# A non-local attention block: rests of pairs first in late ticks, phi cast on another engine, and one query block per image transposed wholly on TensorE

### What does this kernel compute?

```python
# x: (8, 256, 48, 48) f32; w1, w2, w3: (128, 256); w4: (256, 128); biases b1..b4
x_theta = conv1x1(x, w1, b1).reshape(B, -1, 128)     # (8, 2304, 128)
x_phi   = conv1x1(x, w2, b2).reshape(B, 128, -1)     # (8, 128, 2304)
x_g     = conv1x1(x, w3, b3).reshape(B, -1, 128)     # (8, 2304, 128)
att = softmax(einsum('bnc,bcm->bnm', x_theta, x_phi), axis=-1)   # (8, 2304, 2304)
y = einsum('bnm,bmc->bnc', att, x_g).reshape(B, 128, 48, 48)
return x + conv1x1(y, w4, b4)
```

### What does the change do?

It does three things. In ticks 7, 9 and 11 VectorE takes the rest of a pair ahead of the scores of the tick and no longer after them (from tick 13 on there are no scores, so the order against the other work hardly changes). In step 4 the six casts of phi for the next image are ScalarE's, issued at the same ticks; the six of the prologue stay with VectorE. In step 0 of every image TensorE transposes all 9 pairs of the third query block and no longer 6, and the square transposes of `late`, its store to `p_rows` and the four loads back are left out in that step (8 of 48). The other five steps of each image keep them.

```diff
+    REST_FIRST = 7
...
+        def near_before(g_step):
+            return LATE_PAIR * g_step + (PAIRS - LATE_PAIR) * firsts(g_step)
+        def late_before(g_step):
+            return g_step - firsts(g_step)
+        def near_pairs(s):
+            return PAIRS if s == 0 else LATE_PAIR
...
 # SyncE
-                fetch_late(STEPS * n + s, s)
+                if s > 0:
+                    fetch_late(STEPS * n + s, s)
...
-                if has_next(s, last):
+                if has_next(s, last) and s + 1 < STEPS:
                     send_late(STEPS * n + s + 1)
...
 # TensorE
-                    if t % PAIR == 0 and t < LATE_BLOCK:
+                    if t % PAIR == 0 and t // PAIR < near_pairs(s):
                         k = t // PAIR
                         if k >= TURNED:
                             pe.wait_ge(lo_ready, PAIRS * g_step + k - TURNED + 1)
                         elif not first:
-                            pe.wait_ge(lo_ready, PAIRS * (g_step - 1) + LATE_PAIR + k - TURNED + 1)
+                            pe.wait_ge(lo_ready, PAIRS * (g_step - 1) + near_pairs((s - 1) % STEPS) + k - TURNED + 1)
...
 # ScalarE
+            def round_phi(n, c, dubs_before):
+                cols = slice(c * COLS, (c + 1) * COLS)
+                act.wait_ge(phi_staged, STEPS * n + c + 1)
+                act.wait_ge(scores_ready, dubs_before + (GROUP - 1) * DUBS + c // 2 + 1)
+                nc.scalar.activation(phi_hi[:, cols], phi[:, cols], ACT.Copy).then_inc(phi_rounded if c < HALF else phi2_rounded, 1)
...
+                    if s == SPLIT_STEP and not last:
+                        for c in PHI_AT.get(t, ()):
+                            round_phi(n + 1, c, STEP_DUBS * (g_step + 1))
...
 # VectorE
+                    if t % PAIR == 1 and t >= REST_FIRST:
+                        rest_of_probs(g_step, s, t // PAIR)
                     if has_next(s, last):
...
                         for d in DUBS_AT.get(t, ()):
                             scores(STEP_DUBS * (g_step + 1), (s + 1) % STEPS, d)
...
-                    if t % PAIR == 1:
+                    if t % PAIR == 1 and t < REST_FIRST:
                         rest_of_probs(g_step, s, t // PAIR)
...
-                    if t == LATE_SPAN and has_next(s, last):
+                    if t == LATE_SPAN and has_next(s, last) and s + 1 < STEPS:
                         turn_late(g_step + 1, s + 1)
-                    if t == 2 and first:
-                        turn_late(0, 0)
...
-                    if s == SPLIT_STEP and not last:
-                        for c in PHI_AT.get(t, ()):
-                            split_phi(n + 1, c)
```

More of the change, by code:

```diff
@@ L80, in nonlocal_block @@
     LATE_THETA = 3
+    REST_FIRST = 7
     T_SUM, T_YT, T_TURN, T_HI, T_LO, T_OUT, T_STORE = 2, LAG, 8, 9, 10, (T_PROJ + 1, T_PROJ + 4), 1
     PHI_AT = {8: (0,), 10: (1,), 12: (2,), 14: (3,), 16: (4,), 17: (5,)}
+    assert all(t > UNITS + c for t in PHI_AT for c in PHI_AT[t])
     HALF = STEPS // 2
@@ L259, in ring_turned, with firsts @@
             return tensor[:, k % RING, MOVED, :, :, :].rearrange("p r j a -> p j r a")
+        def firsts(g_step):
+            return (g_step + STEPS - 1) // STEPS
+        def near_before(g_step):
[4 more added lines that the diff above has]
+            return PAIRS if s == 0 else LATE_PAIR
         def late_pair(s, k):
@@ L270, in turned_pair @@
         def turned_pair(steps_before, k):
-            return ps_t[:, (LATE_PAIR * steps_before + k) % TURNED, 0:PAIR * MID].rearrange("p (j r a) -> p j r a", j=PAIR, r=QUADS)
+            return ps_t[:, (near_before(steps_before) + k) % TURNED, 0:PAIR * MID].rearrange("p (j r a) -> p j r a", j=PAIR, r=QUADS)
         def ring_block(tensor, t):
@@ L320, in send_late @@
             def send_late(steps_before):
-                sp.wait_ge(late_turned, steps_before + 1)
-                if steps_before:
-                    sp.wait_ge(late_back, 16 * QUADS * steps_before)
+                sp.wait_ge(late_turned, late_before(steps_before) + 1)
+                if late_before(steps_before):
+                    sp.wait_ge(late_back, 16 * QUADS * late_before(steps_before))
                 sp.dma_start(p_rows, late[:, :, :, :]).then_inc(late_sent, 16)
             def fetch_late(steps_before, s):
-                sp.wait_ge(late_sent, 16 * (steps_before + 1))
+                sp.wait_ge(late_sent, 16 * (late_before(steps_before) + 1))
                 run_cols = SPAN * QUAD
@@ L378, in _ @@
             move_both(0, 0)
-            send_late(0)
             def step(n, s, first=False, last=False):
@@ L611, in step @@
                         for j in range(PAIR):
-                            last_mm = nc.tensor.transpose(ps_t[:, (LATE_PAIR * g_step + k) % TURNED, j * MID:(j + 1) * MID],
+                            last_mm = nc.tensor.transpose(ps_t[:, (near_before(g_step) + k) % TURNED, j * MID:(j + 1) * MID],
                                                           prob[:, s % 2, MOVED, (t + j) * MID:(t + j + 1) * MID], ident[:, :])
@@ L756, in step @@
                     if t % PAIR == 0:
-                        if k < LATE_PAIR:
-                            act.wait_ge(turned, LATE_PAIR * g_step + k + 1)
+                        if k < near_pairs(s):
+                            act.wait_ge(turned, near_before(g_step) + k + 1)
                             nc.scalar.activation(ring_turned(pt_hi, k), turned_pair(g_step, k), ACT.Copy).then_inc(hi_ready, 1)
@@ L762, in step @@
                             if k == LATE_PAIR:
-                                act.wait_ge(late_back, 16 * QUADS * (g_step + 1))
+                                act.wait_ge(late_back, 16 * QUADS * (late_before(g_step) + 1))
                             nc.scalar.activation(ring_late(pt_hi, k), late_pair(s, k), ACT.Copy).then_inc(hi_ready, 1)
@@ L812, in rest_of_g, with split_phi @@
                                                op0=ALU.add, op1=ALU.subtract).then_inc(g_staged, 1)
-            def split_phi(n, c):
+            def split_phi(c):
                 cols = slice(c * COLS, (c + 1) * COLS)
-                dve.wait_ge(phi_staged, STEPS * n + c + 1)
+                dve.wait_ge(phi_staged, c + 1)
                 nc.vector.tensor_copy(phi_hi[:, cols], phi[:, cols]).then_inc(phi_rounded if c < HALF else phi2_rounded, 1)
-                if n == 0 and c < HALF:
-                    dve.wait_ge(phi_rounded, HALF * n + c + 1)
+                if c < HALF:
+                    dve.wait_ge(phi_rounded, c + 1)
                     nc.vector.tensor_tensor(phi_lo[:, cols], phi[:, cols], phi_hi[:, cols].bitcast(F32),
@@ L850, in rest_of_probs @@
                 dve.wait_ge(hi_ready, PAIRS * steps_before + k + 1)
-                if k >= LATE_PAIR:
+                if k >= near_pairs(s):
                     nc.vector.tensor_tensor(ring_late(pt_lo, k), late_pair(s, k), ring_late(pt_hi, k).bitcast(F32),
@@ L868, in turn_late @@
                 dve.wait_ge(probs_ready, GROUP * PARTS * steps_before + MOVED * PARTS + 1)
-                if steps_before:
-                    dve.wait_ge(late_sent, 16 * steps_before)
+                if late_before(steps_before):
+                    dve.wait_ge(late_sent, 16 * late_before(steps_before))
                 nc.vector.transpose(late[:, :, :, :].rearrange("p b t a -> p t b a"),
@@ L899, in _ @@
                     theta_chunk(0, c, prologue=True)
-                    split_phi(0, c)
+                    split_phi(c)
                 else:
-                    split_phi(0, c)
+                    split_phi(c)
                     if c < STEPS - 1:
```

### What does the profiler show before the change?

The page is one execution under the profiler, slowest core; times in us unless marked ns, Lnnn a source line. Parts: engine busy times, 40 slices in busy tenths (PEclk is TensorE's granted clock), DMA queues, the critical chain, the costliest instruction groups (busy, mean ns, idle before and its releaser), DMA issues.

```text
span 1304.2 us, 23089 instructions
## 1 busy us (share of the span) xinstructions
PE 1246.4 (96%) x7344; PEld 1201.6 (92%) x7344; DVE 1094.6 (84%) x2314; ACT 908.2 (70%) x2024; POOL 806.1 (62%) x616
## 2 busy tenths in 40 slices
PE   7799999999999999999999999999999999999996
PEld 7699999999989998999999999899998999998995
DVE  6788888878988899788888988889888888888894
ACT  4477667767767676777776767677676767677674
POOL 2267575676666766566666666567674775745454
PEclk9899999999999999999999999999999999999999
DMA  4657758766487755975569567586676776666755
GB/s 149 197 158 206 206 158 224 195 205 189 139 246 211 204 153 156 273 206 160 170 178 280 166 171 195 174 245 178 179 209 178 213 196 182 203 197 176 188 137 142
DMA packets 169238, 247.53 MB, mean 190 GB/s; under 512 B 26784, under 2 KB 107680, under 8 KB 169120
## 3 DMA queue, kind: packets, MB, share of 16 engines
q1 hardware_dynamic: 141536, 205.61, 57.0%
q10 hardware_dynamic: 27584, 40.46, 10.0%
HBM read 76.09 MB, written 56.62 MB: 102 GB/s over the span
## 4 chain that ended last, share of the span: by engine, by line
PE 56%; DVE 17%; SPq 8%; POOL 6%; DMA 5%; ACT 4%; issue 4%; ACTq 0%
PE ps_s L486 9%; PE ps_s L488 9%; PE ps_s L487 9%; DVE quads L862 8%; PE ps_y L486 7%; PE ps_y L488 6%; PE ps_y L487 6%; DVE prob L829 6%; SPq L312 4%; PE ps_s L494 4%; DMA xc<-x 4%; POOL pt_lo L463 3%; PE ps_t L612 2%; SPq L303 2%; ACT prob L686 2%
## 5 line engine op out<-in xcount | busy, mean ns | idle before, releaser
L463 POOL TENSOR_TENSOR pt_lo<-prob,pt_hi 128x512 fp32r<-128x512 f32 x432 | 558.9, 1297 | 326.4 <-ACT pt_hi L768 325.8
L829 DVE TENSOR_SCALAR_CACHE_REDUCE prob<-ps_s 128x768 f32<-128x768 f32 x432 | 406.5, 948 | 93.0 <-PE ps_s L488 54.1
L686 ACT ACTIVATE prob<-prob,neg_max 128x768 f32<-128x768 f32 x432 | 401.8, 930 | 37.2 <-DVE neg_max L835 34.6
L486 PE MATMUL ps_y<-pt_hi,g 128*128 128x384 f32 x864 | 326.3, 378 | 28.4 <-POOL pt_lo L463 13.8
L768 ACT ACTIVATE pt_hi<-prob 128x512 fp32r<-128x512 f32 x432 | 271.9, 629 | 115.4 <-DMA prob<-quads 90.8
L486 PE MATMUL ps_s<-phi_hi,th_hi 128*128 128x384 f32 x864 | 301.0, 348 | 13.0 <-DVE prob L829 11.7
L488 PE MATMUL ps_y<-pt_hi,g 128*128 128x384 f32 x864 | 295.2, 342 | 0.0
L487 PE MATMUL ps_y<-pt_lo,g 128*128 128x384 f32 x864 | 294.9, 341 | 0.0
L487 PE MATMUL ps_s<-phi_lo,th_hi 128*128 128x384 f32 x864 | 292.2, 338 | 0.0
L488 PE MATMUL ps_s<-phi_hi,th_lo 128*128 128x384 f32 x864 | 291.7, 338 | 0.0
L862 DVE STREAM_TRANSPOSE quads<-prob 128x768 f32<-128x768 f32 x288 | 268.8, 958 | 0.4 <-ACT prob L686 0.4
(11 more groups left out here) (93 smaller groups left out, 1527.2 us busy)
## 6 DMA issues: line engine op xcount, KB each, us to landing
prob<-quads SPq DMA_DIRECT2D x384, 144.0 KB, 3.2
prob<-quads SPq DMA_DIRECT2D x480, 72.0 KB, 2.1
prob<-quads ACTq DMA_DIRECT2D x288, 72.0 KB, 3.2
xc<-x SPq DMA_DIRECT2D x48, 384.0 KB, 6.2
g_rows<-g_stage SPq DMA_DIRECT2D x48, 384.0 KB, 4.2
g<-g_rows SPq DMA_DIRECT2D x48, 384.0 KB, 7.5
p_rows<-late SPq DMA_DIRECT2D x48, 384.0 KB, 4.7
prob<-p_rows SPq DMA_DIRECT2D x192, 96.0 KB, 2.5
```

Of the source, the lines that this page charges most:

```text
L463: nc.gpsimd.tensor_tensor(ring_moved(pt_lo, k), moved_pair(s, k), ring_moved(pt_hi, k).bitcast(F32), ALU.subtract).then_inc(lo0_ready, 1)
L486: nc.tensor.matmul(dst, w_pair[0], x_pair[0], start=begin, stop=False)
L686: nc.scalar.activation(prob[:, s % 2, q, cols], prob[:, s % 2, q, cols], ACT.Exp, bias=neg_max[:, s % 2, q:q + 1], accum_out=part_sum[:, s ...
L829: nc.vector.tensor_scalar(prob[:, s % 2, q, part * 2 * UNIT:(part + 1) * 2 * UNIT].rearrange("p (u c) -> p u c", u=2), ps_s[:, at:at + 2, ...
```

### How long did it take before?

| what | value |
| --- | --- |
| median of 3 runs | 1307.36 us (1305.08 to 1310.01) |
| the profiled execution's own time | 1306.0 us |
| its span in the trace | 1304.2 us |
| TensorE (PE) matmul busy | 1246.4 us, 96% |
| VectorE (DVE) busy | 1094.6 us, 84% |
| ScalarE (ACT) busy | 908.2 us, 70% |
| GpSimd (POOL) busy | 806.1 us, 62% |
| DMA | 247.53 MB, mean 190 GB/s |

### Faster or slower?

New time over old: 1.0035, so close to no change.

The changed kernel takes 1310.97 us in the median (1307.95 to 1318.8), and the kernel before, measured beside it, 1307.41 us (1303.26 to 1310.33). The ratio is 1.0035 with a 95% interval of 1.0021 to 1.0049: 4.6 us slower by the ratio, 3.6 us by the two medians, where 1300 us was forecast.

A forecast was written before the change was run, and what follows sets the result against it. The prediction took TensorE to bound the kernel, with 1246.4 us of matmuls in a span of 1304.2 us. It summed 8 + 6 + 3 us won and 9.1 us paid to about 8 us less: 1300 us, range 1288 to 1311 us.

The forecast's parts named there:

- the way that the prediction named for a loss: Rests before copies: VectorE idles for pt_hi, score banks free late, copy waits +12 us, 1320 us; over 0.5% slower: 0.17.
- TensorE bounds the kernel, and only its waits can be won back: Whole span: TensorE idles 57.8 of 1304.2 us, some 37 us in three waits; shorter VectorE or ScalarE alone gives nothing.
- The transposes cost 9.1 us: First step of each image: 48 more transposes on full TensorE, 0.19 us each, add about 9.1 us.
- Rests first win about 6 us: Ticks 7, 9, 11: about 6 of 11.7 us waited for VectorE's rests won; copies pushed back about 0.4 us.
- The casts on ScalarE win 8 of the 13.8 us waited for GpSimd, and some of the wait for copies: Step 4: GpSimd's queue no longer waits for VectorE's casts; 8 of 13.8 us won, plus some of the copies' 11.7 us.
- Less DMA traffic wins 3 us: Around each image's first step: less DMA traffic gives perhaps 3 us.

### Why was the prediction wrong?

The forecast was 1300 us, 8 us faster. The changed kernel took 1310.97 us against 1307.41 us, a ratio of 1.0035 (1.0021 to 1.0049). The time lies just inside the stated range of 1288 to 1311 us, but on the other side of the kernel before, and not by the way that the prediction named for a loss.

**The main cause.** Two parts of the change cost time, and the third won less than they cost. Alone, the added transposes made the kernel 0.28% slower (0.13 to 0.43%, about 3.7 us) and the rests ahead of the scores 0.21% slower (0.07 to 0.36%, about 2.7 us); the casts of phi on ScalarE alone moved it by -0.05% (-0.2 to +0.1%). With either the transposes or the rests taken out of the changed kernel, it took the time of before (ratios 0.9997 and 1.0002). An estimate: if the three prices simply add up, +3.4 us for the transposes, +2.5 us for the rests and -2.0 us for the casts meet all six of these ratios to within 1.3 us, where each is known to within some 2 us.

**TensorE bounds the kernel, and only its waits can be won back: right.** VectorE's busy time fell by 22.8 us, and the kernel became slower.

**The transposes cost 9.1 us: the right sign, twice too much.** The price was taken from busy time, 0.19 us a transpose, and busy times of matmuls overlap. Counted from start to start in full stretches, a pair adds 0.22 us, so 24 pairs add 5.3 us; the same number of transposes read by nobody cost 0.42% (0.25 to 0.59%, 5.5 us). The first step of an image, with three pairs more, went from a level of 25.44 us to 25.97 us, by 0.53 us. The Trainium skill, in "TensorE: Matmul & The Clock Gate", section "Step-by-step: what each phase is for", says that the drain of one matmul overlaps the fill of the next, so that the spacing and not the latency is the price in a stream. The trace agrees: the transposes have records of 272 ns in the mean, and the matmul behind a pair starts 0.14 us after the pair does.

**Rests first win about 6 us: wrong, and this is the step that turned the sign.** The wait for VectorE's rests fell nearly as foreseen, from 11.7 to 6.6 us in all (4.5 and 3.5 us of it are one wait in the first image) and from 0.60 to 0.30 us in a step without projections. But it was priced as if the freed time stayed free. The rest now stands ahead of the last copy of scores, the row maximum and the exponentials follow 0.33 us later, and the next step's first transposes need those exponentials: they start at the same moment as before (10.30 us into the step, before 10.31 us). On top, the matmul behind the waiting pair comes 0.45 us after it, 0.14 us before, so such a step takes 23.94 us and not 23.63 us. This stands in the trace at the start of the transposes in all twelve steps of this kind (steps 5 of seven images, steps 0 to 4 of the last), which makes 3.7 us; in the step times themselves it can be read in the last image only, as the steps 5 scatter by more. Steps with projections have slack there and did not move (25.46 us against 25.44 us). The prediction's way to the other side had the rests ahead of the copies in it, but with the score banks as the place of the wait, and a loss of 12 us. That wait rose from 11.7 to 12.0 us with the rests alone; the time went through the exponentials.

**The casts on ScalarE win 8 of the 13.8 us waited for GpSimd, and some of the wait for copies: the mechanism right in step 4, the size wrong.** TensorE's wait for GpSimd in a step 4 went from 1.0 to 0.2 us, but over the whole span it fell by 3.2 us with the casts alone and by 4.3 us in the whole change, not by 8 us. The wait for copies of scores did not fall; it rose from 11.7 to 13.5 us with the casts alone and to 13.6 us in the whole change. Each step 4 went from 27.8 to 27.26 us, 3.9 us over seven. Of this the kernel with the casts alone shows 0.7 us, no more than its interval allows to be nothing; on top of the transposes or of the rests the casts won about 3 us (1.0028 to 1.0002, and 1.0021 to 0.9997). What becomes of the difference, if there is one, is open. The step with the boundary to the next image was longer with the casts alone (25.36 against 24.51 us in the mean), but as long in kernels without the moved casts (25.3 us), so its length is not shown to be their doing.

**Less DMA traffic wins 3 us: not shown.** The kernel with the transposes in use was 1.8 us less slow than the one with unused transposes (1.0028 against 1.0042), and the intervals overlap. DMA traffic does bear on the kernel at another place: with two thirds of the loads of g cut it became 0.50% faster (0.35 to 0.65%), and the boundary step fell from 24.51 to 23.82 us. The casts on top of that cut brought 1.0 us by the medians and 2.1 us by the ratios, with overlapping intervals.

### What carries over to other kernels?

Price an instruction added to a full engine by the spacing of its starts, not by its record's length. When a wait is shortened by putting its producer ahead of other work, follow that other work to its next reader on the bounding engine: here a copy led through a maximum and an exponential to the next step, and the wait was only moved. Time the stages on the bounding engine's own marks: effects of 0.3 us a step stand clear there as levels, where whole runs scatter by some us. But do not add the levels up and take the sum for the time. The steps 5 of single executions differed from those before by -0.8 to +8.3 us in all among the kernels that left the loads of g alone, and which stage gives a gain back can be told only where that stage follows the change from kernel to kernel.

### What was not expected of the hardware?

A pair of transposes that had to wait holds up the matmul after it as well: 0.45 us from start to start where 0.14 us is normal. The weight loads show it; the one for the next product came only after a gap of its own, before which the profile shows no wait. The loads of TensorE in the kernel with the rests first alone:

```profile
1209.74 0.19 PEld L489 LDWEIGHTS ps_s<-phi_hi,th_lo 128*128 128x128 f32 x1
1210.36 0.20 PEld L613 LDWEIGHTS ps_t<-ident,prob 128*128 128x128 f32 x2 [0.43 <-issue]
1210.81 0.19 PEld L487 LDWEIGHTS ps_y<-pt_hi,g 128*128 128x128 f32 x1 [0.24 <-issue]
```

The addition of 0.3 us does not grow with the wait. In step 4 of the last image, where TensorE has no scores left to compute, the pair of the kernel before came 0.90 us after the matmul ahead of it, and the next matmul 0.44 us after the pair:

```profile
1275.82 0.34 PE L488 MATMUL ps_y<-pt_hi,g 128*128 128x384 f32 x1
1276.72 0.41 PE L612 MATMUL ps_t<-ident,prob 128*128 128x128 f32 x2 [0.56 <-ACT prob L686]
1277.16 0.41 PE L486 MATMUL ps_y<-pt_hi,g 128*128 128x384 f32 x1
```

With the rests first these were 1.57 and 0.43 us. So a wait of 0.3 us at such a place cost 0.6 us, and a longer one its length and 0.3 us. Why the load could not be issued earlier was not tried.

The end of the kernel scatters by itself: the same work, from tick 8 of image 8's step 4 to tick 8 of step 5, took 19.68 us at a granted clock of 1.00 in the kernel before and 22.30 us at 0.85 in the kernel with the rests first alone:

```profile
1266.76:1286.44 19.68, 15.33 (x85) 13.54 (x84) 11.65 (x28) 13.01 (x33) 11.33 (x10) 1.00 0.75 193
```

```profile
1272.09:1294.39 22.30, 17.94 (x85) 15.91 (x84) 12.07 (x28) 13.39 (x33) 11.93 (x10) 0.85 0.75 195
```

Some 0.3 us of it is the later start of the transposes, which the rests bring; but the kernel with the casts alone, where nothing in this image was changed, took 22.11 us for it. So more than 2 us of difference between two single profiles can be this alone.
